# Graph convolution on one core: supports and output with a 512-column moving operand, and scaling and stores on ScalarE

## What was changed

The high and the low part of the weights, and of support 3, lie side by side in one tensor. In the supports and in the output, the stationary high part meets both in one matmul of 512 columns; the product with the stationary low part, of 256 columns, is added to the left half. Each result tile so takes a whole bank, in two halves. VectorE sums them. The scaling is split into two ScalarE activations, run during the next graph's step, and ScalarE issues these stores. GpSimd's root and the moments run once for a graph.

```diff
-        w_hi = sb("w_hi", [P, 3, FT, F], F32R)
-        w_lo = sb("w_lo", [P, 3, FT, F], F32R)
+        w = sb("w", [P, 3, FT, 2, F], F32R)
+        w_hi, w_lo = w[:, :, :, 0], w[:, :, :, 1]
+        s3 = sb("s3", [P, MT, 2, F], F32R)
+        s3_hi, s3_lo = s3[:, :, 0], s3[:, :, 1]
+        s_rest = sb("s_rest", [P, MT, F])
-        acc_a = [bank(f"acc_a{k}") for k in range(2)]
-        acc_b = [bank(f"acc_b{k}") for k in range(2)]
-        acc_c = [bank(f"acc_c{k}") for k in range(2)]
+        pair_p, pair_q, pair_r = [[bank(f"pair_{n}{h}") for h in range(2)] for n in "pqr"]
...
         # TensorE
+            def support(pairs, hT_hi, hT_lo, layer, lo_ready, done, c, s3_read=None):
+                def hi_pass(acc, cols, k):
+                    return nc.tensor.matmul(acc[:], hT_hi[:, k, cols], w[:, layer, k].rearrange("p a f -> p (a f)"),
+                                            start=k == 0, stop=k == FT - 1)
+                def lo_pass(acc, cols, k):
+                    nc.tensor.matmul(acc[:, :F], hT_lo[:, k, cols], w_hi[:, layer, k], start=False, stop=False)
+                for m, acc in enumerate(pairs[0] + pairs[1]):
...
+                    if m >= PER_BANK and s3_read is not None:
+                        pe.wait_ge(s3_lo_ready, s3_read + m - PER_BANK + 1)
+                    hi_pass(acc, cols, 0)
+                    lo_pass(acc, cols, 0)
...
+                    lo_pass(acc, cols, 1)
+                    hi_pass(acc, cols, 1).then_inc(done, 1)
...
             def output(r, u, parts):
-                pe.wait_ge(s3_lo_ready, 2 * b + 2)
+                    if i == 0:
+                        pe.wait_ge(s3_lo_ready, MT * (b + 1))
+                    elif pair is pair_r:
+                        pe.wait_ge(s2_lo_ready, MT * (b + 1) + PER_BANK)
...
                         for k in range(MT):
-                            mm = three_passes(acc[:, at:at + F], adjT_hi[s][:, k, cols], adjT_lo[s][:, k, cols],
-                                              s3_hi[:, k], s3_lo[:, k], k == 0, k == MT - 1)
+                            if k == 1:
+                                for m in range(MT):
+                                    nc.tensor.matmul(pair[at][:, :F], adjT_lo[s][:, m, cols], s3_hi[:, m],
+                                                     start=False, stop=False)
+                            mm = nc.tensor.matmul(pair[at][:], adjT_hi[s][:, k, cols],
+                                                  s3[:, k].rearrange("p a f -> p (a f)"),
+                                                  start=k == 0, stop=k == MT - 1)
...
         # ScalarE
+            def scale(r, u, i):
+                act.wait_ge(rstd_ready, b + 1)
+                for n in HALF_PARTS[i][1]:
+                    nc.scalar.activation(y[s][:, n], y[s][:, n], ACT.Identity, bias=minus_mean[:, n:n + 1]
+                                         ).then_inc(y_centred, 1)
+                    act.wait_ge(y_centred, MT * b + n + 1)
+                    nc.scalar.activation(y[s][:, n], y[s][:, n], ACT.Copy, scale=rstd[:, n:n + 1]
+                                         ).then_inc(y_scaled, 1)
...
+            def step(r, u, done=True):
+                ax(b + 1)
+                hi_of_turn(r, u + 2, 0)
+                hi_of_turn(r, u + 2, 1)
+                if done:
+                    scale(r, u - 1, 0)
+                h2(b)
+                if done:
+                    store(r, u - 1, 0)
+                h1(b + 1)
+                s3_of(b)
+                if done:
+                    scale(r, u - 1, 1)
+                s2(b + 1)
+                if done:
+                    store(r, u - 1, 1)
+                hi_of_turn(r, u + 2, 2)
+                hi_of_turn(r, u + 2, 3)
...
         # VectorE
+            def lo_of_both(lo, pairs, hi, hi_ready, rest_done, lo_ready, c):
+                for m, acc in enumerate(pairs[0] + pairs[1]):
+                    dve.wait_ge(hi_ready, MT * c + m + 1)
+                    nc.vector.tensor_tensor(s_rest[:, m], acc[:, :F], hi[m].bitcast(F32), ALU.subtract
+                                            ).then_inc(rest_done, 1)
+                    dve.wait_ge(rest_done, MT * c + m + 1)
+                    nc.vector.tensor_tensor(lo[m], s_rest[:, m], acc[:, F:], ALU.add).then_inc(lo_ready, 1)
...
             def add(r, u, parts):
-                    nc.vector.tensor_tensor(y[s][:, mine].rearrange("p t f -> p (t f)"), acc[:, :len(tiles) * F],
-                                            x_rows[s][:, mine].rearrange("p t f -> p (t f)"), ALU.add
-                                            ).then_inc(y_added, 1)
+                    for n, acc in zip(tiles, pair):
+                        dve.wait_ge(y_done, MT * b + n + 1)
+                        nc.vector.tensor_tensor(y[s][:, n], acc[:, :F], x_rows[s][:, n], ALU.add).then_inc(y_begun, 1)
+                        dve.wait_ge(y_begun, MT * b + n + 1)
+                        nc.vector.tensor_tensor(y[s][:, n], y[s][:, n], acc[:, F:], ALU.add).then_inc(y_added, 1)
...
             def step(r, u):
                 ax(b + 1)
                 turn_pair(r, u + 2, 0)
                 h2(b)
+                hi_of_x(r, u + 2)
                 h1(b + 1)
-                if turning:
-                    hi_of_x(r, u + 2)
-                s3(b)
+                s3_of(b)
                 s2(b + 1)
                 turn_pair(r, u + 2, 2)
                 add(r, u, HALF_PARTS)
-                scale(r, u, HALF_PARTS, mean)
+                moments(r, u)
```

More of the change, by code:

```diff
@@ L133, in gcn_resnorm @@
         bias_loaded, b3_loaded = sem("bias_loaded"), sem("b3_loaded")
-        stored = [sem(f"stored{s}") for s in range(SLOTS)]
+        y_free = [sem(f"y_free{s}") for s in range(SLOTS)]
         const_set = sem("const_set")
@@ L158, in gcn_resnorm @@
         rstd_ready, y_normed = sem("rstd_ready"), sem("y_normed")
+        last_rstd_ready, last_var_ready, last_mean_ready = [
+            sem(n) for n in ("last_rstd_ready", "last_var_ready", "last_mean_ready")]
+        y_centred, y_scaled = sem("y_centred"), sem("y_scaled")
         def graph(r, u):
@@ L187, in load_w, with step @@
                 sp.dma_start(w_raw[:, n], w.rearrange("(t p) h -> p t h", p=P)).then_inc(w_loaded[n], DMA)
[L189 to L196, removed]
-                b = graph(r, u)
[L198 to L206, removed]
+            def step(r, u):
+                b = graph(r, u)
+                sp.wait_ge(adjT_hi_ready, MT * (b + 1))
+                load_adj(r, u + SLOTS)
+                sp.wait_ge(y_added, MT * (b + 2))
+                load_x(r, u + SLOTS)
             for t in range(MT):
@@ L225, in _, with store_last @@
                 for u in range(SLOTS):
[L226 to L232, removed]
+                    step(r, u)
+            for b in range(LOOPED, B - SLOTS):
+                step(0, b)
+            def store_last(tiles):
+                mine = slice(tiles.start, tiles.stop)
+                sp.dma_start(out_dram[B - 1, :, mine], y[(B - 1) % SLOTS][:, mine]
+                             ).then_inc(y_free[(B - 1) % SLOTS], DMA)
+            sp.wait_ge(y_normed, 2)
+            store_last(range(2))
+            sp.wait_ge(y_normed, 3)
+            store_last(range(2, 3))
+            for b in (B - 3, B - 2):
+                sp.wait_ge(y_free[b % SLOTS], 2 * dma_count(0, b) + 1)
+            sp.wait_ge(y_free[(B - 1) % SLOTS], 2 * dma_count(0, B - 1 - SLOTS) + 3 * DMA + 1)
         @block.gpsimd
@@ L261, in step @@
                     lo_of_x(r, u + 2)
-                root(r, u, HALF_PARTS)
+                root(r, u)
+            for s in range(SLOTS):
+                nc.gpsimd.memset(y[s][:, 0, :1], 0.0).then_inc(y_free[s], 1)
             nc.gpsimd.memset(ident[:], 0.0).then_inc(const_set, 1)
@@ L280, in _ @@
                     step(r, u, True)
-            for b in range(LOOPED, B - 1):
+            for b in range(LOOPED, B - 2):
                 step(0, b, b + 2 < B)
+            bias_x(0, B - 2)
             bias_x(0, B - 1)
-            root(0, B - 1, LAST_PARTS)
+            root(0, B - 2)
+            root_last()
         @block.tensor
@@ L346, in dense1 @@
                             pe.wait_ge(ax_lo_ready, 2 * c + k + 1)
-                        mm = three_passes(acc_c[h][:], w_hi[:, 0, k, cols], w_lo[:, 0, k, cols],
+                        mm = three_passes(pair_r[h][:], w_hi[:, 0, k, cols], w_lo[:, 0, k, cols],
                                           axT_hi[:, k], axT_lo[:, k], k == 0, k == FT - 1)
                     mm.then_inc(h1_done, 1)
[L351 to L363, removed]
@@ new lines, in support2, with support3, support3_last @@
+            def support2(r, u, first=False):
+                support([pair_r, pair_p], h1T_hi, h1T_lo, 1, h1_lo_ready, s2_done, graph(r, u),
+                        None if first else MT * (graph(r, u) - 1))
+            def support3(r, u):
```

(131 more changed lines are left out.)

172 lines of the change are left out of this document (78 added, 94 removed).

## The program it belongs to

```python
def _gcn_layer(x, adj, W, b):
    support = jnp.einsum('bnf,fh->bnh', x, W)
    return jnp.einsum('bnm,bmh->bnh', adj, support) + b

h = relu(_gcn_layer(x, adj, W1, b1))
h = relu(_gcn_layer(h, adj, W2, b2))
y = x + _gcn_layer(h, adj, W3, b3)
out = (y - mean(y)) / sqrt(var(y) + 1e-5)      # over the 256 features
```

## Baseline

| what | value |
|---|---|
| median of 3 runs | 420.79 us |
| the profiled execution | 420.77 us |
| its span | 419.0 us |
| mean granted TensorE clock | 0.991 |
| busy: PE, PEld | 408.6 us (98%), 366.8 us (88%) |
| busy: DVE, ACT, POOL | 308.9 us (74%), 173.7 us (41%), 102.6 us (24%) |
| chain that ended last | PE 95%, DVE 2%, DMA 1% |
| one graph (start of axT_hi on ACT, 203.23 to 228.17) | 24.94 us |
| DVE from the first s_lo of support 2 (218.00) to the turning (219.21) and the first add (221.79) | 1.21 and 2.58 us |
| DVE from mean_gap (223.29) to the next add (223.91) | 0.62 us |
| DVE scaling of a graph (from 226.03 to axT_lo at 229.75), with GpSimd's root between | 3.72 us |
| DVE axT_lo (204.81) to turning (206.01), and to the end of ACT's adjT_hi (207.94) | 1.20 and 1.93 us |

### One profiled run, no edit

How to read it: one execution, slowest core, us unless ns; L and a number is a source line. 1 busy time by engine, 2 the same in 40 slices (tenths; PEclk the granted TensorE clock), 3 DMA queues, 4 the chain that set the end, 5 groups by cost and what they waited for, 6 DMA issues and landing times.

```text
span 419.0 us, 6953 instructions
## 1 busy us (share of the span) xinstructions
PE 408.6 (98%) x2533; PEld 366.8 (88%) x2533; DVE 308.9 (74%) x653; ACT 173.7 (41%) x292; POOL 102.6 (24%) x76
## 2 busy tenths in 40 slices
PE   7999999999999999999999999999999999999993
PEld 4889989898898989989898898989989898998993
DVE  3646877959788695877969687795977869685556
ACT  3526263262624516263352625426163451625230
POOL 3041222323023232212323122232302323221022
PEclk8999999999999999999999999999999999999997
DMA  7794054170713518063270804518062361101002
GB/s 225 221 168 65 1 136 66 51 150 25 152 23 115 85 50 150 3 148 50 73 127 25 169 7 122 79 50 150 25 140 37 104 100 45 55 2 50 2 2 101
DMA packets 135805, 35.06 MB, mean 84 GB/s; under 512 B 117104, under 2 KB 134768, under 8 KB 135792
## 3 DMA queue, kind: packets, MB, share of 16 engines
q1 hardware_dynamic: 135648, 34.74, 37.0%
q10 hardware_dynamic: 144, 0.13, 0.1%
HBM read 26.48 MB, written 8.39 MB: 83 GB/s over the span
## 4 chain that ended last, share of the span: by engine, by line
PE 95%; DVE 2%; DMA 1%; issue 0%; ACT 0%; SPq 0%; POOL 0%; DVEq 0%
PE acc_b L290 11%; PE acc_b L292 10%; PE acc_b L291 10%; PE acc_c L290 10%; PE acc_c L292 10%; PE acc_c L291 10%; PE acc_a L328 5%; PE acc_a L329 5%; PE acc_a L292 5%; PE acc_a L290 5%; PE acc_a L332 5%; PE acc_a L291 5%; DMA x_rows<-in_x 1%; DVE y L652 1%; DVE stats L638 0%
## 5 line engine op out<-in xcount | busy, mean ns | idle before, releaser
L240 POOL TENSOR_TENSOR x_lo<-x_rows,x_hi 128x1024 fp32r<-128x1024 f32 x15 | 36.1, 2407 | 159.7 <-DVE x_hi L598 149.0
L290 PE MATMUL acc_c<-s_hi,adjT_hi 128*128 128x256 f32 x248 | 69.5, 280 | 0.3 <-DVE s_lo L571 0.3
L291 PE MATMUL acc_c<-s_lo,adjT_hi 128*128 128x256 f32 x248 | 69.2, 279 | 0.0
L292 PE MATMUL acc_c<-s_hi,adjT_lo 128*128 128x256 f32 x248 | 69.2, 279 | 0.0
L476 ACT ACTIVATE axT_hi<-acc_a 128x512 fp32r<-128x512 f32 x32 | 19.2, 599 | 105.9 <-PE acc_a L292 104.7
L255 POOL TENSOR_TENSOR rstd<-var_eps,minus_half 128x2 f32<-128x2 f32 (+1 forms) x34 | 24.8, 730 | 146.8 <-DVE var_eps L626 142.4
L469 ACT ACTIVATE adjT_hi<-turned 128x512 fp32r<-128x512 f32 x62 | 36.6, 599 | 56.3 <-DVE turned L554 51.6
L652 DVE TENSOR_SCALAR y<-y,mean,rstd 128x256 f32<-128x256 f32 x60 | 51.1, 893 | 4.7 <-POOL rstd L255 4.7
L290 PE MATMUL acc_b<-adjT_hi,s_hi 128*128 128x512 f32 x128 | 49.8, 389 | 0.0
L292 PE MATMUL acc_b<-adjT_hi,s_lo 128*128 128x512 f32 x128 | 49.8, 389 | 0.0
L291 PE MATMUL acc_b<-adjT_lo,s_hi 128*128 128x512 f32 x128 | 49.8, 389 | 0.0
(11 more groups left out here) (83 smaller groups left out, 967.3 us busy)
## 6 DMA issues: line engine op xcount, KB each, us to landing
adj_raw<-in_adj SPq DMA_DIRECT2D x60, 256.0 KB, 4.5
out_y<-y SPq DMA_DIRECT2D x31, 256.0 KB, 2.2
x_rows<-in_x SPq DMA_DIRECT2D x15, 512.0 KB, 3.5
adj_raw<-in_adj SPq DMA_DIRECT2D x1, 1024.0 KB, 7.6
w_raw<-in_W SPq DMA_DIRECT2D x3, 256.0 KB, 5.2
x_rows<-in_x SPq DMA_DIRECT2D x4, 128.0 KB, 4.0
b_rows<-in_b SPq DMA_DIRECT2D x1, 512.0 KB, 12.8
out_y<-y SPq DMA_DIRECT2D x1, 128.0 KB, 2.3
```

Source lines behind the costliest of these rows:

```text
L240: nc.gpsimd.tensor_tensor(x_lo[:], x_rows[s][:], x_hi[:].bitcast(F32), ALU.subtract).then_inc(x_lo_ready, 1)
L290: nc.tensor.matmul(acc, st_hi, mv_hi, start=start, stop=False)
L291: nc.tensor.matmul(acc, st_hi, mv_lo, start=False, stop=False)
L292: return nc.tensor.matmul(acc, st_lo, mv_hi, start=False, stop=stop)
```

## Measured

Change in run time: +1.6%.

The changed kernel takes 427.43 us (median of 4 runs, 426.25 to 429.04) against 420.6 us for the kernel before (now four runs, 420.29 to 421.15): a ratio of 1.0161, 95% interval 1.0141 to 1.0182. It is slower by 6.8 us. The profiled execution took 426.25 us, with a span of 424.5 us.

A forecast was written before the change was run, and what follows sets the result against it. TensorE, 98% busy, bounds the kernel before; after the change a VectorE and ScalarE loop of 25.1 us makes its output wait. Sum: 420.8 + 2.5 (fourteen periods) - 0.8 (tail) = 422.5 us, range 415.3 to 430.

The forecast's parts named there:

- a loop 0.4 us longer than TensorE's work: VectorE and ScalarE, serving stages in order, need 25.1 us a graph against TensorE's 24.65, so the output waits for s3_lo.
- the tail loses 0.8 us: At the kernel's end, some 0.8 us less, since the last scaling of the graph before leaves VectorE.
- a loop of 25.1 us: VectorE's and ScalarE's stages from the end of support 3's low part to the next one, claimed to take 25.1 us.
- The terms of the loop: Stage times on VectorE and ScalarE, from one end of support 3's low part to the next, summed to 25.1 us.
- the turning: Loop stage between support 2's low part and sum and statistics, put at 2.6 us.
- A scaling activation: Small ScalarE activation, eight a graph, estimated at 0.35 to 0.4 us each; first half of the scaling in the loop 1.5.
- the two hidden layers' evictions with the store's issue: Loop stages behind the first half of the scaling: evictions put at 5.3 us, a store issue at 0.3.
- sum and statistics: Loop stage between the turning and the moments, put at 4.75 us.
- a merged pair costs 0.227 us instead of 0.235: TensorE, supports and output: 0.008 to 0.009 us less for each of 32 pairs, 0.28 a graph, 4.3 for fifteen graphs.
- fourteen periods of the loop add 2.5 us: Over the graphs, fourteen periods of 25.1 us against 24.94 before were claimed to add 2.5 us.

## Afterwards

### Why the prediction had the direction right and the size wrong

The main cause of the outcome: the change takes next to nothing off TensorE, and makes TensorE wait for VectorE and ScalarE in three places: 0.2 us and 0.1 behind it at the output of nearly every graph, 1.9 us once at the start, and 2.1 us once in the tail. With the scaling moved later on ScalarE and the two single waits taken out, the kernel takes 420.3 us instead of 427.4, a ratio of 0.9978 to the kernel before; that is what the change is worth without most of its waits.

The forecast was +1.7 us. The two profiled executions differ by 5.5: in the tail +1.7 where -0.8 was forecast, at the start +0.9 where nothing was, in the loop +2.9 where +2.5 was. The last 1.3 us of the 6.8 lie outside these two executions. The direction was nearly an even bet (0.48 slower, 0.42 faster), and that it came out is in part luck: it hung on a loop 0.4 us longer than TensorE's work, whose terms were off by as much and cancelled.

- **That the tail loses 0.8 us, since the last scaling of the graph before leaves VectorE: this is the step that failed.** The tail, from the last axT_hi to the end, grew by 1.7 us. The scaling did leave, and gave what was forecast. From the last output's first matmul to the first sum of it on VectorE, the kernel before took 3.43 us (406.44 to 409.87), with the scaling in between, and the changed kernel 2.52 (412.48 to 415.00), with TensorE as the one waited for. Timeline of the kernel before, PE, then DVE:

```profile
406.44 0.36 PE L290 MATMUL acc_c<-s_hi,adjT_hi 128*128 128x256 f32 x1 [0.26 <-DVE s_lo L571]
407.45 2.49 DVE L652 TENSOR_SCALAR y<-y,mean,rstd 128x256 f32<-128x256 f32 x4
```

  The same of the changed kernel:

```profile
412.48 0.36 PE L300 MATMUL turned<-s,adjT_hi 128*128 128x256 f32 x1 [0.32 <-DVE s L648]
415.00 0.42 DVE L731 TENSOR_TENSOR y<-turned,x_rows 128x256 f32<-128x256 f32 x1 [1.97 <-PE turned L302]
```

  What was left out is the wait that the change gives to the last hidden2, for the output's first sums, which VectorE reaches only behind support 2's slower low part: TensorE stood for 2.1 us. The forecast costed VectorE's work in the tail and not what each new wait of TensorE names. With this wait alone removed the gap fell to 0.5 us, the tail to 41.2 us (41.15 before the change), and the kernel took 425.5 us, 1.9 less. Another 0.4 us of the tail lie behind the issue of the last store (2.9 us before, 3.3 after), which no run explains.
- **The start: no term was given to it.** Support 2 of graph 0 now ends in the banks that the next aggregate writes, so that TensorE waits 1.9 us for VectorE's eight pieces. With support 2 of graph 0 in other banks the gap fell to 0.65 us, and the trace was 1.2 us further on when the loop began. The stretch table shows only +0.9 us, as the profiled execution of the kernel before had lost 1.6 us at its start to the lower clock.
- **That the output waits for the low part of support 3 (s3_lo) in each graph, because VectorE and ScalarE form a loop of 25.1 us: right that it waits and by how much, not in what closes the loop.** The period after is 25.17 us, and TensorE's output starts 0.05 us behind VectorE's last piece of that low part. With the scaling moved later in ScalarE's step, nothing else, the period fell to 24.82 us in ten of thirteen graphs and the time to 423.9 us. But VectorE stands idle for 0.41 us in each graph until the copy of TensorE's aggregate is there. Without the 256-column matmuls, where TensorE is early, VectorE and ScalarE alone took 24.62 us, and TensorE alone takes 24.82; the period of 25.17 is longer than both. It belongs to a path through all three, 14.47 us on VectorE and ScalarE and 10.69 us of TensorE's output and aggregate.
- **The terms of the loop: the sum is right because its errors cancel.** The low parts and the turning held: dependent pieces of 256 columns stand 0.45 us apart and the free ones 0.34 (forecast 0.44 and 0.33), a support's low part takes 3.16 us (3.1), the turning 2.6 (2.6). A scaling activation took 0.50 us instead of the estimated 0.35 to 0.4, so that the half in the loop costs 1.9 us, not 1.5, and VectorE's idle 0.41 us had no term. Against that the two hidden layers' evictions with the store's issue took 4.9 us (211.21 to 216.13) and not 5.6, and sum and statistics 4.6 and not 4.75. The Trainium skill, in "VectorE: DVE Perf Modes", section "The DRAIN you can't avoid", states for a chain of eight copies on VectorE that a semaphore after each costs nothing extra. This trace differs: a piece that waits for the one before starts 0.11 us later than one that need not, and the measurement decides. The same page of the Trainium skill, in its "Rules for kernel authors", says to minimize the number of chained operations and not the semaphores. The trace agrees as far as it goes: twelve pairs of pieces stand where there were four whole pieces and two adds, and at 0.79 us each they take 9.5 of the 25.17 us.
- **That a merged pair costs 0.227 us instead of 0.235, which gains 0.28 us a graph: wrong in size.** A merged pair is one matmul of 512 columns in place of two of 256. Where nothing waits, the merging gave 0.125 us a graph, 0.004 us for each of 32 pairs. The 0.227 was read in stages where only 512-column matmuls follow each other. Alone, the wide ones on the joined operand take 0.226 us too, but among 256-column ones they take 0.232 to 0.235. Grouping them by width brought back only 0.03 us a graph, so the cost is not that of the change of width; what it is stays open. The Trainium skill, in "TensorE: Matmul & The Clock Gate", section "Back-to-back issue gap", gives an isolated gap of N/2.4 + 2.5 ns. An estimate from it is 2.5 ns for each merged pair, 0.08 us for 32, nearer to the measured 0.125 than the forecast of 0.28; the strides in the kernel before (0.227 and 0.1175) are both above the formula.
- **That fourteen periods of the loop add 2.5 us: nearly right, in part by luck.** From the third to the last graph's axT_hi the difference was +2.9 us in thirteen periods. The working is loose: 14 times 25.1 less 24.94 is 2.2 us, and the terms of the loop as listed make 25.15, which would give 2.9. That the saving of the merging was too high did no harm, because TensorE's own work did not set the period.
- **What the profiled run does not hold:** it was the fastest of four by 1.1 us, with spans of 424.5 to 427.2 us at granted clocks of 0.999 to 0.991. In the run with the scaling later, the 2.1 us gap in the tail was followed by 3.5 us at or near the lower clock, with 512-column matmuls 0.42 to 0.43 us apart. That such stretches make the rest of the 6.8 us is likely, but no trace of the changed kernel's slower executions shows it.

### What to carry to other kernels

A loop through the engines that serve the bottleneck can be summed from the old trace. Here the sum came within 0.1 us in 25, but single terms were off by 0.4 to 0.7 us and cancelled, so that a margin of 0.4 us was less sure than it looked. Sum also the paths that change from one engine to another: neither the bottleneck's own work (24.82 us) nor the loop of the others (24.62) was as long as the period (25.17). Do the same for the first and the last iteration, where each wait has to be read by what it names and not by the engine's work. Before counting a saving in a matmul's fixed part, take its stride from a stretch with the same mix of widths. When an engine has idle time, where in its order the new work stands matters more than how much it is: moving the same eight activations of a graph behind the supports took 3.5 us off the 427.4.

### What the runs showed of the hardware that was not expected

A 512-column matmul that takes 0.226 us among its like took 0.232 to 0.235 us in stages with 256-column ones, even as the third to sixth in a row. ScalarE activations of 128x256 with a per-partition bias or scale, SBUF to SBUF, took 0.50 and 0.51 us each, while the copy of the same size from PSUM took 0.38. A TensorE gap of 2.1 us was in one run followed by a fall of the granted clock to 1.2 GHz (0.57 over 4 us), and in two traces of nearly the same code, the changed kernel's among them, it was not. At each wrap of a loop of three graphs VectorE stood idle for 0.38 to 0.43 us without a releaser in the profile; the changed kernel waited 0.41 us for the aggregate's copy at that place in each graph anyway, and with the scaling later TensorE's wait came back in just these graphs.
